# Attention layer: a reordered prologue, four PSUM banks for scores and three single banks for transposed scores

## What was changed

In the prologue ScalarE takes the standard deviation before it copies the weights, VectorE splits the weights and clears the first query operand, and GpSimd makes most of its clears after the last rotation. The first group's query rows are sent by ScalarE's queue, its key rows by SyncE's, with a semaphore for each of the two key slots. In the loop the score ring has four banks; the transposed scores have three single banks, with one exponential for each tile; the heads are taken in another order, and the values matmuls come before the last transposed tile of the slot.

```diff
-TURNS = (0, 2, 1, 3)
+T_TURNS = (2, 0, 3, 1)
...
-        st_ps = [sp.ps(f"scoresT{b}", [P, 2, BANK]) for b in range(2)]
+        st_ps = [sp.ps(f"scoresT{b}", [P, BANK]) for b in range(3)]
...
+        fourth_ps = sp.ps("scores3", [P, BANK])
...
-        ring = [mx_ps[0], mx_ps[1], third_ps]
+        ring = [mx_ps[0], mx_ps[1], third_ps, fourth_ps]
...
-            return TURNS[r % GQ], half * (TT // 2) + r // GQ, c
+            i, r = divmod(r, TT)
+            return 2 * (r % 2) + i, half * (TT // 2) + r // 2, c
...
+            st_bank.append(1 if k == GQ * SLOTS - 1 else k % 3)
...
             def load_group(g):
                 b = g % 2
                 if g >= 2:
-                    sync.wait_ge(scoresT_done, 2 * SLOTS * (g - 1))
+                    sync.wait_ge(scoresT_done, GQ * SLOTS * (g - 1))
+                sync.wait_ge(hi_done, 4)
+                sync.wait_ge(lo_done, 4)
...
+            sync.wait_ge(consts, 1)
+            place_minus(0)
+            for half in range(2):
+                for i in range(2):
+                    sync.wait_ge(hi_done, 2 * half + 1)
+                    load_k(0, kT_hi, (0, 1), i, half_cols(half), kz_first[half][i])
+                    sync.wait_ge(lo_done, 2 * half + 1)
+                    load_k(0, kT_lo, (3,), i, half_cols(half), kz_first[half][i])
+            sync.wait_ge(consts, 2)
+            place_minus(1)
             sync.wait_ge(q_clear, 2)
-            for half in range(2):
-                sync.wait_ge(hi_done, 3 * half + 1)
-                load_k(0, kT_hi, (0, 1), half_cols(half), kz_first[half])
-                sync.wait_ge(hi_done, 3 * half + 2)
-                load_q(0, qT_hi, (0, 3), half_cols(half), q_first[half])
...
         @block.gpsimd
         def _(pool):
...
+            nc.gpsimd.memset(f32(kz[0][:]), 0.0).then_inc(kz_clear, 1)
             nc.gpsimd.memset(minus[:], -1.0).then_inc(consts, 1)
-            nc.gpsimd.memset(none[:], 0.0).then_inc(consts, 1)
+            pool.wait_ge(roped_done, TT)
             nc.gpsimd.memset(zeros[:], 0.0).then_inc(zeros_in, 1)
-            nc.gpsimd.memset(f32(kz[0][:]), 0.0).then_inc(kz_clear, 1)
-            split(0, w_hi, w_lo, w_raw)
-            nc.gpsimd.memset(f32(kz[1][:]), 0.0).then_inc(kz_clear, 1)
-            for b in range(2):
-                nc.gpsimd.memset(f32(qs[b][:]), 0.0).then_inc(q_clear, 1)
             nc.gpsimd.memset(v_all[:, :, :, HD:2 * HD], 1.0).then_inc(v_clear, 1)
             nc.gpsimd.memset(v_all[:, :, :, 2 * HD:], 0.0).then_inc(v_clear, 1)
...
         @block.vector
         def _(dve):
-            ln.vector(nc, xres)
+            def split_weights():
+                dve.wait_ge(wh, 1)
+                nc.vector.tensor_tensor(w_lo[:], w_raw[:], f32(w_hi[:]), ALU.subtract).then_inc(wl, 1)
+
+            nc.vector.memset(f32(qs[0][:]), 0.0).then_inc(q_clear, 1)
+            ln.vector(nc, xres, split_weights)
...
-            act.wait_ge(w_in, 16)
-            nc.scalar.copy(w_hi[:], w_raw[:]).then_inc(wh, 1)
-            ln.scalar(nc)
+            def high_weights():
+                act.wait_ge(w_in, 16)
+                nc.scalar.copy(w_hi[:], w_raw[:]).then_inc(wh, 1)
+
+            ln.scalar(nc, high_weights)
...
+            def load_first_q(src, pieces, w, half):
+
+                for piece in pieces:
+                    at, row = w * SPAN + piece * PAIR_ROWS, w * PAIR_ROWS
+                    act.dma_start(f32(qs[0][at:at + PAIR_ROWS, half_cols(half)]), f32(src[row:row + PAIR_ROWS, 0, half_cols(half)])
+                                  ).then_inc(q_first[half], 16)
...
-            def exp_pair(g, s, pair):
+            def exp_head(g, s, i):
                 n = SLOTS * g + s
-                act.wait_ge(scoresT_done, 2 * n + pair + 1)
-                if not (isinstance(n, int) and n < 2):
+                act.wait_ge(scoresT_done, GQ * n + i + 1)
+                if i == 0 and not (isinstance(n, int) and n < 2):
                     act.wait_ge(pv_done, n - 1)
-                nc.scalar.activation(probs[s % 2][:, 2 * pair:2 * pair + 2, :], st_ps[pair][:], ACT.Exp,
+                nc.scalar.activation(probs[s % 2][:, i, :], st_ps[st_bank[GQ * s + i]][:], ACT.Exp,
                                      scale=SCALE).then_inc(exp_done, 1)
...
-                    scoresT(g, b, s, 0)
-                    scoresT(g, b, s, 1, jobs(2))
-                    jobs(1)
-                    if s > 0:
-                        values(g, b, s - 1)
-                    elif not first:
-                        values(g - 1, 1 - b, SLOTS - 1)
+
+                    for i in range(GQ):
+                        if i == GQ - 1:
+                            if s > 0:
+                                values(g, b, s - 1)
+                            elif not first:
+                                values(g - 1, 1 - b, SLOTS - 1)
+                        scoresT(g, b, s, i)
+                        jobs(1)
                     jobs(len(todo))
```

More of the change, by code:

```diff
@@ L628, in attention_layer @@
         zeros = sp.sb("zeros", [P, 2, 2, TT // 2])
-        rmax = sp.sb("max", [P, 2, TT // 2, GQ])
+        rmax = sp.sb("max", [P, 2, HALF // 2])
         tops = sp.sb("max_parts", [P, 2, STACK])
@@ L641, in attention_layer @@
         third_ps = sp.ps("scores2", [P, BANK])
+        fourth_ps = sp.ps("scores3", [P, BANK])
         ln = LayerNorm(sp, stats, [mx_ps[0], mx_ps[1], o_ps, third_ps], keep_f32=False)
         o_tok, oT_hi, oT_lo = ln.xn, ln.hi, ln.lo
-        ring = [mx_ps[0], mx_ps[1], third_ps]
-        k_bank, q_bank = [mx_ps[0][:], o_ps[:]], [mx_ps[1][:], st_ps[0][:, 1, :]]
-        q1_bank = [third_ps[:], st_ps[1][:, 1, :]]
+        ring = [mx_ps[0], mx_ps[1], third_ps, fourth_ps]
+        k_bank, q_bank = [mx_ps[0][:], o_ps[:]], [mx_ps[1][:], st_ps[2][:]]
+        q1_bank = [third_ps[:], fourth_ps[:]]
         w_in, wo_in, tab_in = sp.sem("w_in"), sp.sem("wo_in"), sp.sem("tab_in")
@@ L654, in attention_layer @@
         raw_done, q1_lo = sp.sem("q1_raw_done"), sp.sem("q1_lo_done")
-        kz_first = [sp.sem(f"kz_first{h}") for h in range(2)]
+        kz_first = [[sp.sem(f"kz_first{h}{i}") for i in range(2)] for h in range(2)]
         q_first = [sp.sem(f"q_first{h}") for h in range(2)]
@@ L702, in attention_layer @@
         table = [job for s in range(SLOTS) for job in slot_jobs(s)]
-        bank_of, free_from = {}, [0, 1, 2]
+        bank_of, free_from = {}, [0, 1, 2, 3]
         for k, job in enumerate(table):
@@ L706, in attention_layer @@
             bank_of[job] = bank
-            free_from[bank] = k + 3
+            free_from[bank] = k + len(ring)
+        st_bank, st_before = [], []
+        for k in range(GQ * SLOTS):
+            st_bank.append(1 if k == GQ * SLOTS - 1 else k % 3)
+        for k in range(GQ * SLOTS):
+            back = 1
+            while st_bank[k - back] != st_bank[k]:
+                back += 1
+            st_before.append(back)
         def lead_bank(n):
-            return n % 2 if n >= LEAD_SCORES_T else (3, 5, 0, 1, 4, 6)[n % 6]
+            return (0, 1, 3)[n % 3] if n >= LEAD_SCORES_T else (4, 5, 0, 1, 6, 3)[n % 6]
         def bank_view(bank):
-            return ring[bank][:] if bank < 3 else st_ps[(bank - 3) // 2][:, (bank - 3) % 2, :]
+            return ring[bank][:] if bank < 4 else st_ps[bank - 4][:]
         def chunk_bank(g, n):
@@ L734, in _, with place_minus @@
             sync.dma_start(wo_raw[:], w_o.rearrange("(k p) n -> p k n", p=P)).then_inc(wo_in, 16)
-            sync.wait_ge(consts, 2)
-            for b in range(2):
+            def place_minus(b):
                 sync.wait_ge(kz_clear, b + 1)
@@ L741, in _, with load_k @@
                         sync.dma_start(f32(kz[b][at:at + 2, i, :]), minus[:]).then_inc(kz_minus, 16)
-            def load_k(g, src, pieces, cols, done):
+            def load_k(g, src, pieces, i, cols, done):
                 for w in range(2):
[L746 to L750, removed]
+                    for piece in pieces:
+                        at = w * SPAN + piece * PAIR_ROWS + i * HD
+                        sync.dma_start(f32(kz[g % 2][at:at + HD, i, cols]), f32(src[g * HD:(g + 1) * HD, cols])
+                                       ).then_inc(done, 16)
             def load_q(g, src, pieces, cols, done):
@@ L766, in load_group @@
                     sync.wait_ge(q1_lo, 2)
-                load_k(g, kT_hi, (0, 1), slice(0, S), kz_in[b])
-                load_k(g, kT_lo, (3,), slice(0, S), kz_in[b])
+                for i in range(2):
+                    load_k(g, kT_hi, (0, 1), i, slice(0, S), kz_in[b])
+                    load_k(g, kT_lo, (3,), i, slice(0, S), kz_in[b])
                 load_q(g, qT_hi, (0, 3), slice(0, S), q_in[b])
@@ L789, in send_out @@
                                        ).then_inc(o_out[half], 16)
-            sync.wait_ge(q_clear, 2)
-            for half in range(2):
-                sync.wait_ge(hi_done, 3 * half + 1)
```

(117 more changed lines are left out.)

## The computation

```
x = x + attention(layernorm(x))          # 32 query heads, 8 key/value heads, head size 8
q, k = rope(x @ Wq.T), rope(x @ Wk.T);  v = x @ Wv.T
scores = einsum('bkgqd,bkld->bkgql', q, k) * 8 ** -0.5
out = einsum('bkgql,bkld->bkgqd', softmax(scores), v)
return out @ Wo.T
```

## Baseline

| What | Value |
|---|---|
| time, median of 3 | 1677.78 us (1677.04 to 1677.88) |
| profiled execution | 1684.23 us, its span 1682.4 us |
| PE busy | 1460.8 us (87%) |
| DVE busy | 1089.4 us (65%) |
| ACT busy | 846.8 us (50%) |
| POOL busy | 489.9 us (29%) |

### One profiled run, no edit

How to read it: one execution, slowest core, us unless ns; L and a number is a source line. 1 busy time by engine, 2 the same in 40 slices (tenths; PEclk the granted TensorE clock), 3 DMA queues, 4 the chain that set the end, 5 groups by cost and what they waited for, 6 DMA issues and landing times. The chain is left out here.

```text
span 1682.4 us, 24339 instructions
## 1 busy us (share of the span) xinstructions
PE 1460.8 (87%) x7712; PEld 1021.4 (61%) x7712; DVE 1089.4 (65%) x1946; ACT 846.8 (50%) x1206; POOL 489.9 (29%) x409
## 2 busy tenths in 40 slices
PE   3999369999999966999497987899999999998697
PEld 3566243333333334665386775788888887887586
DVE  4122379999999953112476775777787778777375
ACT  1222115777777741221432776666756675765332
POOL 1344310000000021443100113556556556565100
PEclk9999778999999996999799998899999999999799
DMA  8432201111111009222301002323222323231200
GB/s 298 132 49 45 56 20 23 27 27 27 27 27 27 8 22 340 45 45 40 103 1 33 26 22 82 94 76 101 80 87 85 94 77 104 68 103 38 76 1 26
DMA packets 83008, 111.79 MB, mean 66 GB/s; under 512 B 11905, under 2 KB 60801, under 8 KB 82913
## 3 DMA queue, kind: packets, MB, share of 16 engines
q1 hardware_dynamic: 73536, 96.44, 19.4%
q0 software_dynamic: 9376, 14.16, 4.8%
HBM read 89.99 MB, written 11.93 MB: 61 GB/s over the span
## 5 line engine op out<-in xcount | busy, mean ns | idle before, releaser
L918 DVE TENSOR_REDUCE attn_max_chunks<-attn_scores 128x1 f32<-128x512 f32 x488 | 305.4, 684 | 23.9 <-PE attn_scores L1147 23.8
L1059 ACT ACTIVATE attn_probs<-attn_scoresT 128x1024 f32<-128x1024 f32 x256 | 247.9, 1022 | 122.3 <-PE attn_scoresT L1163 122.1
L1147 PE MATMUL attn_scores<-attn_k_picks,attn_q_group 64*128 64x512 f32 x488 | 185.8, 462 | 10.9 <-DVE attn_max_chunks L918 2.3
L1147 PEld LDWEIGHTS attn_scores<-attn_k_picks,attn_q_group 64*128 64x128 f32 x488 | 85.0, 190 | 173.2 <-DVE attn_max_chunks L918 164.8
L1577 DVE SCALAR_TENSOR_TENSOR ssm_scan_x<-ssm_scan_proj,ssm_w_conv,ssm_scan_x 128x1023 f32<-128x1023 f32 (+2 forms) x96 | 123.0, 1282 | 79.5 <-ACT ssm_scan_x L1572 73.8
L1163 PE MATMUL attn_scoresT<-attn_q_group,attn_k_picks 64*128 64x512 f32 x512 | 151.7, 433 | 3.3 <-ACT attn_probs L1059 3.3
L401 DVE TENSOR_TENSOR moe_h<-moe_silu,moe_up 128x512 f32<-128x512 f32 x46 | 31.7, 688 | 188.4 <-PE moe_up L516 188.4
L1175 PE MATMUL attn_o<-attn_probs,attn_v_group 128*32 128x512 f32 x1024 | 138.0, 611 | 0.4 <-ACT attn_probs L1059 0.3
L62 PE MATMUL ssm_scan_proj<-ssm_xnT_hi,ssm_w_in_hi 128*128 128x512 f32 x256 | 109.6, 428 | 23.2 <-DVE ssm_scan_x L1577 21.4
L448 ACT ACTIVATE moe_silu<-moe_gate 128x512 f32<-128x512 f32 x46 | 27.5, 597 | 199.6 <-PE moe_gate L516 199.6
L286 POOL DMA_INDIRECT moe_sums<-moe_y,moe_token x46 | 72.7, 1581 | 164.8 <-DVE moe_y L410 158.9
(11 more groups left out here) (338 smaller groups left out, 3193.1 us busy)
## 6 DMA issues: line engine op xcount, KB each, us to landing
ssm_cum_all<-ssm_cums SPq DMA_DIRECT2D x32, 512.0 KB, 3.8
ssm_scan_exp_cum<-ssm_cums SPq DMA_DIRECT2D x32, 512.0 KB, 3.7
moe_w_gate_up<-in_moe_w SPq DMA_DIRECT2D x16, 512.0 KB, 11.3
moe_w_up<-in_moe_w SPq DMA_DIRECT2D x16, 512.0 KB, 11.2
moe_w_down<-in_moe_w SPq DMA_DIRECT2D x16, 512.0 KB, 11.5
ssm_w_in<-in_in_w SPq DMA_DIRECT2D x64, 128.0 KB, 2.7
ssm_scan_w_out<-in_out_w SPq DMA_DIRECT2D x8, 512.0 KB, 3.8
moe_sums<-main_residual SPq DMA_DIRECT2D x2, 1024.0 KB, 5.6
```

Of the source, the lines that this page charges most:

```text
L918: return nc.vector.tensor_reduce(rmaxc[:, half, place:place + 1], chunk_bank(g, n), AX_X, ALU.max).then_inc(reduced, 1)
L1059: nc.scalar.activation(probs[s % 2][:, 2 * pair:2 * pair + 2, :], st_ps[pair][:], ACT.Exp, scale=SCALE).then_inc(exp_done, 1)
L1147: nc.tensor.matmul(chunk_bank(g, n), qs[b][head_rows(j), t * P:(t + 1) * P], kz[b][head_rows(j), j % 2, c * BANK:(c + 1) * BANK], start=Tr ...
```

## Expected

VectorE's row maxima were taken to set the loop's pace, a serial chain the prologue's. The sum was 1677.8 - 12.5 (prologue) - 15 (loop) + 2 (loads) = about 1652 us, 8 times in 10 between 1641 and 1664.

## Measured

New time over old: 0.9976, so close to no change.

| What | Before | After |
|---|---|---|
| time, median of 20 | 1678.64 us (1675.53 to 1683.37) | 1675.13 us (1670.48 to 1680.12) |
| ratio to before | | 0.9976, 95% interval 0.9966 to 0.9985 |
| profiled execution, its span | 1684.23 us, 1682.4 us | 1677.07 us, 1674.9 us |
| issue of the weights' load to first transposed score tile | 195.66 to 261.6, 65.9 us | 195.03 to 245.9, 50.9 us |
| first to last transposed score tile | 261.6 to 611.8, 350.2 us | 245.9 to 602.3, 356.4 us |

The kernel is faster by 0.24%, about 4 us, where 1652 us was forecast. The prologue became 15.0 us shorter and the loop 6.2 us longer. The two profiled executions are 7.2 us apart, the medians 3.5 us: the profiled execution of before lies 5.6 us above its median, that of after 1.9 us.

The account below looks back on a forecast made before the run.

Parts of the forecast that it names:

- The prologue: Attention prologue: standard deviation first, clears moved, query rows on two queues; 12 to 13 us less.
- the wait for query rows: Late prologue: PE waits 7.09 us behind a single queue; two queues and a one-slot wait remove about 5 us.
- The loop: Attention loop: a fourth score bank removes two thirds of VectorE's 23.6 us idle before row maxima, 15 us.
- The sentence on ScalarE: Loop: four 512-wide exponentials cost about what two of 1.02 us do, still below the 2.73 us slot.
- its way to a slower kernel: Loop: PE and ScalarE wait on each other, 0.2 us a slot, 25 us in all, 1690 us; slower: 0.05.
- The late loads: Loop: a group's loads begin later and must land within five shorter slots; 2 us lost.
- the loop's 13 us less: Loop terms together: 15 us less from VectorE's idle time, 2 us lost to late loads.

## Review

### Why the prediction was wrong

**The prologue, forecast at 12 to 13 us less, was right and a little small.** From the issue of the weights' load to the first transposed tile the stretch fell from 65.9 to 50.9 us. With the new prologue alone and the old loop put back, the kernel took 1668.05 us, 0.9923 of before. VectorE's idle time went from 5.20 to 1.17 us and the first four normalisations from 6.02 to 1.38 us, as forecast; the wait for query rows fell by 6.6 us where 5 were counted. That the normalisations were slow only beside GpSimd's clears is borne out: before, the first of the four alone took 5.06 us and ended at 206.85 us, just behind the last of GpSimd's clears (206.70 us), and the same four take 1.38 us with those clears moved. The Trainium skill, page "SBUF — State Buffer", section "Who interferes with whom", says that GpSimd and a VectorE operation that uses both port pairs exclude each other for whole instructions. This case's 6.02 and 1.38 us agree with it if a normalisation is such an operation, which no trace here shows.

**The loop was the step that failed, with its term of 15 us less.** The prediction said that a fourth score bank would let PE run ahead and remove two thirds of VectorE's 23.6 us of idle time, 15 us. The loop grew from 350.2 to 356.4 us, and VectorE's idle time before its reductions was 28.4 us. The bank did what was said, as the wait of PE's weight loads for maxima fell from 157.1 to 0.2 us. But the bank was taken from the transposed scores, and the weight loads' wait for exponentials rose from 8.9 to 183.0 us. The main cause: four transposed tiles a slot turn through three banks, PE takes its work in order, and the values matmuls are one block of 1.00 us. Behind the block three tiles go at once, the fourth waits for the first one's exponential, and the next block stands behind the fourth. From the first tile it is 0.53 us to its exponential, 0.65 to the fourth tile, 0.51 to the block and 1.00 to the next slot's first tile, 2.69 us in all. An ordinary slot of the old kernel took 2.71 us. The slot thus stayed where it was; the 15 us forecast would have taken 15/128 = 0.12 us from each.

Two runs bear the chain out. With the values moved behind the fourth tile the chain was again 2.69 us and nothing was gained (0.9982 of before). With the block cut into two halves of 256 columns, and four key loads left out, an ordinary slot fell to 2.47 us, a group to 41.1 us and the time to 1654.03 us (0.9839); with the loads left out and the block whole the time was 1671.07 us (0.9944). With the loads short, cutting the block is worth about 18 us; with the full loads it was not measured.

What made the loop longer than before are two smaller costs, told below: without ScalarE's jumps the stretch from first to last transposed tile was 352.0 us, and with shorter loads 353.2 us, against 356.4 us with both costs and 350.2 us in the old kernel. That the kernel is faster at all is the prologue's doing.

**The sentence on ScalarE asked the wrong question.** The prediction held that four exponentials of 512 columns cost about what two of 1024 do and stay below the slot. That is true: four take 2.06 us back to back, two took 1.94. But it judged ScalarE by its busy time a slot; what set the pace was when a bank came free in relation to PE's order. The prediction named this mechanism, PE and ScalarE waiting on each other in each slot, as its way to a slower kernel, at 0.2 us more a slot, and gave a slower kernel a chance of 0.05. The waiting came, but with an ordinary slot at 2.69 us: enough to take the loop's gain, not the prologue's. Nor was it the doubled handshakes: the run with the block in halves has as many, and its slot is 2.47 us.

**The late loads were right in kind and too small.** The prediction counted 2 us lost because a group's loads begin later and must land in a shorter time. With four of a group's loads left out from the third group on, a group without a jump fell from 44.1 to 43.5 us, its slot that waits for them from 3.34 to 2.68 us, the stretch from first to last transposed tile from 356.4 to 353.2 us, and the time to 1671.07 us (0.9944 of before, against 0.9976): 3 to 5 us.

**One cost was not in the sum.** ScalarE's loop body holds twice as many exponentials; after its two jumps back it stood for 3.06 and 3.26 us, where the old kernel shows no such gap. With ScalarE's loop written out both gaps went, the stretch from first to last transposed tile fell to 352.0 us, and the time was 1672.42 us (0.9947 of before, against 0.9976): about 5 us.

So 12.5 us forecast for the prologue became 15, and the loop's 13 us less became 6 us more. It stays open why the profiled pair differs by 3.6 us more than the medians; after the attention layer the two traces are 1.1 us apart.

### What to carry to other kernels

When a buffer is moved from one ring to another, write down for both rings the chain that now turns through them in the order in which the engine issues its work: with n banks and more than n tiles between two long blocks, the last tile waits for the first one's consumer and the block waits for that tile. Busy time per slot does not show this. Here moving the block did not cure it, and cutting the block did. Before trusting a loop's gain, look at what the last instruction of a slot releases elsewhere, here the next group's loads, and at what the loop's body adds in instructions.

### What the runs showed of the hardware that was not expected

A jump back to a long loop body cost ScalarE 3.06 and 3.26 us here, and writing the loop out removed it; the kernel with half as many exponentials in the body shows no gap. With the values in halves, PE's body has twice as many values matmuls; there PE too shows two gaps marked "issue", 6.3 us together, TensorE's granted clock behind each of them was 0.66 of full speed (371 to 376 and 458 to 462 us), and the two groups that hold a jump took 45.2 us (363.15 to 408.38) and 45.4 us (449.47 to 494.84) against 41.1 us for the others. PE's part and ScalarE's were not separated in that run. The Trainium skill, page "Advanced Engine Details and Errata", section "Control Flow Timing", puts a branch at about 51 ns and one with a comparison at about 108 ns. The gaps measured here are some thirty times the larger of the two, so they are more than the branch itself. The whole change's trace gives a hint of what they are: in each gap two packets went through the DMA queue that the profile names "q14 instruction" (377.40 to 380.46 and 467.08 to 470.34 us), and over the whole execution that queue carried 56 packets, against 47 with ScalarE's loop written out. That points to instructions being fetched; that these were ScalarE's is not shown.

The issue of the weights' load, which begins the attention layer, lay between 192.3 and 195.7 us in the eight traces, though nothing ahead of it was changed. Starts of stages in two traces are therefore to be compared by stretches, not by the clock of the span.
